# A graph network on one core: the attention's mask moved from GpSimd to ScalarE, and the spread row of destination numbers sent one group earlier

## What was changed

ScalarE makes the mask, as relu(HIDE - HIDE x count), in four pieces per block, after its first four copies of the block two before; GpSimd no longer does. VectorE waits for each piece. In the message passes SyncE's step for group g sends the spread row of group g+1 instead of that of g; the first two are sent ahead of the loop.

```diff
-                def step(g, u, n):
+                def spread(g, u, n):
+                    if n is not None:
+                        sp.wait_ge(pick_ready[u], n)
+                        sp.nop(nofuse=True)
+                    sp.dma_start(rel_row[:, u, :], rel_tab[bass.ds(g, 1), :].broadcast_to([3 * WIN, TG * P])
+                                 ).then_inc(rel_ld[u], 16)
+
+                def step(g, u, n, ahead):
                     if n is not None:
                         for q in range(PAIRS):
                             sp.wait_ge(gathered[u][q], n * 32)
                             sp.nop(nofuse=True)
                     sp.dma_start(idx_st[:, u, :], idx[bass.ds(g * P, P), :]).then_inc(idx_ld[u], 16)
-                    if n is not None:
-                        sp.wait_ge(pick_ready[u], n)
-                        sp.nop(nofuse=True)
-                    sp.dma_start(rel_row[:, u, :], rel_tab[bass.ds(g, 1), :].broadcast_to([3 * WIN, TG * P])
-                                 ).then_inc(rel_ld[u], 16)
+                    if ahead is not None:
+                        spread(g + 1, 1 - u, ahead)
                     at_row = window(sp, g)
...
-                step(0, 0, None)
-                step(1, 1, None)
-                with sp.Fori(1, BODIES) as j:
+                def both(j, more):
                     for u in range(2):
-                        step(2 * j + u, u, p * BODIES + j)
+                        step(2 * j + u, u, p * BODIES + j, p * BODIES + j + u if u == 0 or more else None)
                         store_counts(l, p, 2 * j + u - 2, u)
+
+                spread(0, 0, None)
+                spread(1, 1, None)
+                step(0, 0, None, None)
+                step(1, 1, None, p * BODIES + 1)
+                with sp.Fori(1, BODIES - 1) as j:
+                    both(j, True)
+                both(BODIES - 1, False)
...
-            for b in range(NB):
-                pool.wait_ge(cnt_ld[b % 2], 16 * (b // 2 + 1))
-                pool.nop(nofuse=True)
-                if b >= 2:
-                    pool.wait_ge(s_min, 4 * (b - 1))
-                    pool.nop(nofuse=True)
-                for c0, c1 in ((0, 2 * SC), (2 * SC, NC)):
-                    gp.tensor_scalar(mask[:, b % 2, c0:c1], cnt[:, b % 2, c0:c1], 0.0, BIG / 2,
-                                     ALU.is_equal, ALU.mult).then_inc(mask_done, 1)
...
+            def hide(b, i):
+                j, n = PAIRSC[i]
+                if i == 0:
+                    act.wait_ge(cnt_ld[b % 2], 16 * (b // 2 + 1))
+                    act.nop(nofuse=True)
+                    if b >= 2:
+                        act.wait_ge(s_min, 4 * (b - 1))
+                        act.nop(nofuse=True)
+                here = slice(j * SC, (j + n) * SC)
+                nc.scalar.activation(mask[:, b % 2, here], cnt[:, b % 2, here], ACT.Relu, scale=-HIDE,
+                                     bias=big_c[0:BLK, :]).then_inc(mask_done, 1)
+
+            for b in range(2):
+                for i in range(4):
+                    hide(b, i)
             for k in range(len(EXP_PARTS)):
                 exponents(0, k)
             for b in range(NB):
                 for j in range(TURNS):
                     back(b, j)
+                    if b + 2 < NB and j < 4:
+                        hide(b + 2, j)
                     if b + 1 < NB and j >= TURNS - len(EXP_PARTS):
                         exponents(b + 1, j - (TURNS - len(EXP_PARTS)))
...
             def lowest(b, i):
                 j, n = PAIRSC[i]
-                if i < 2:
-                    v.wait_ge(mask_done, 2 * b + i + 1)
-                    v.nop(nofuse=True)
+                v.wait_ge(mask_done, 4 * b + i + 1)
+                v.nop(nofuse=True)
                 v.wait_ge(s_ps, 4 * b + i + 1)
                 v.nop(nofuse=True)
```

More of the change, by code:

```diff
@@ L22 @@
 BIG = 3.0e38
+HIDE = 1.0e33
 EPS = 1e-5
@@ L78, in build @@
         eps_c = sb("eps_c", [P, 1])
+        big_c = sb("big_c", [P, 1])
         dst0 = sb("dst0", [P, TILES])
@@ L751, in _ @@
             v_.memset(ones16[:, :], 1.0)
+            v_.memset(big_c[:, :], HIDE)
             v_.memset(eps_c[:, :], EPS).then_inc(const_done, 1)
```

## The computation

```python
for _ in range(2):
    edge_feat = concat([h[src], h[dst]])
    messages = mlp2(edge_feat, msg_W1, msg_b1, msg_W2, msg_b2)
    att = sigmoid(mlp2(edge_feat, att_W1, att_b1, att_W2, att_b2))
    aggregated = segment_sum(messages * att, dst)
    h = mlp2(concat([h, aggregated]), upd_...) + h + global_repr
x = layernorm(x + h)

q, k, v = x @ Wq + bq, x @ Wk + bk, x @ Wv + bv
s = sum(q[dst] * k[src], -1)
m = segment_max(s, dst)
e = exp(s - m[dst])
w = e / segment_sum(e, dst)[dst]
agg = segment_sum(w[:, None] * v[src], dst)
x = layernorm(x + relu(where(deg > 0, agg, v) @ Wl + bl))
```

## Baseline

| what | value |
|---|---|
| median of 3 runs | 2907.0 us (2905.54 to 2914.24) |
| profiled execution | 2918.23 us, span 2916.4 us |
| busy: PE, DVE, ACT, POOL | 1981.2, 2112.0, 997.0, 1857.6 us |
| chain that ended last, largest entry | DMA rel_row<-rel_tab, 25% of the span |
| message passes | about 140 to 1160 us and 1220 to 2240 us |
| attention's blocks | about 2340 to 2890 us |
| ScalarE exponent of 125x1000 in the attention | 1.128 us |
| ScalarE copy of 125x500 in the attention | 0.572 us |

### Its profile

The page is one execution under the profiler, slowest core; times in us unless marked ns, Lnnn a source line. Parts: engine busy times, 40 slices in busy tenths (PEclk is TensorE's granted clock), DMA queues, the critical chain, the costliest instruction groups (busy, mean ns, idle before and its releaser), DMA issues.

```text
span 2916.4 us, 51416 instructions
## 1 busy us (share of the span) xinstructions
PE 1981.2 (68%) x9382; PEld 1211.3 (42%) x9382; DVE 2112.0 (72%) x7954; ACT 997.0 (34%) x2818; POOL 1857.6 (64%) x1661
## 2 busy tenths in 40 slices
PE   3566666666776666667766676676667777767666
PEld 1233334333443333234433343344344455555555
DVE  4677777777777777577777777777777556677775
ACT  1333333333333333333333333333333222333233
POOL 5477777777777776177777777777777334454443
PEclk8777777777667777976777767767876888888888
DMA  2555555555554554355555555555555112111120
GB/s 81 162 151 149 146 149 149 152 149 147 145 153 143 149 146 130 130 147 153 154 152 148 151 152 149 152 152 154 150 149 144 49 48 82 65 73 71 63 89 30
DMA packets 219101, 372.50 MB, mean 128 GB/s; under 512 B 71182, under 2 KB 139634, under 8 KB 215922
## 3 DMA queue, kind: packets, MB, share of 16 engines
q0 software_dynamic: 75264, 205.62, 25.2%
q1 hardware_dynamic: 143783, 166.23, 17.7%
HBM read 313.28 MB, written 58.39 MB: 127 GB/s over the span
## 4 chain that ended last, share of the span: by engine, by line
DMA 27%; DVE 21%; issue 14%; ACT 13%; PE 12%; SPq 8%; DVEq 3%; POOL 2%; ACTq 1%; POOLq 0%
DMA rel_row<-rel_tab 25%; ACT arena L638 7%; DVE junk L914 5%; PE psum_main L1344 5%; DVE arena L897 4%; SPq L372 3%; DVE arena L1076 3%; SPq L387 3%; ACT csb L627 2%; DVEq L288 2%; DVE arena L1100 2%; PE scat L1369 2%; ACT arena L633 2%; PE psum_main L1358 2%; ACT arena L703 1%
## 5 line engine op out<-in xcount | busy, mean ns | idle before, releaser
L543 POOL DMA_INDIRECT arena<-A_tab,idx_st x1568 | 1520.9, 970 | 610.6 <-issue 473.9
L1209 PE MATMUL psum_main<-bwin,oht 126*128 126x256 bf16 x1568 | 362.3, 335 | 637.8 <-DVE arena L897 310.9
L1220 PE MATMUL scat<-arena,oh 128*42 128x129 f32 x3136 | 697.8, 404 | 20.9 <-ACT arena L638 20.4
L1220 PEld LDWEIGHTS scat<-arena,oh 128*42 128x42 f32 x3136 | 519.3, 180 | 201.5 <-issue 159.4
L897 DVE TENSOR_TENSOR arena<-arena,psum_main 128x512 f32<-128x512 f32 x784 | 531.6, 678 | 17.4 <-DMA arena<-A_tab,idx_st 17.4
L638 ACT ACTIVATE arena<-arena 128x128 f32<-128x128 f32 x1568 | 501.0, 391 | 36.2
L579 POOL TENSOR_SCALAR arena<-arena 125x896 bf16<-125x896 f32 (+1 forms) x50 | 279.0, 5594 | 350.1 <-DMA arena<-C_tab 350.1
L1209 PEld LDWEIGHTS psum_main<-bwin,oht 126*128 126x128 bf16 x1568 | 105.4, 104 | 831.3 <-DVE arena L897 486.0
L633 ACT ACTIVATE arena<-lg,attb 128x4 f32<-128x4 f32 x392 | 117.9, 301 | 910.1 <-DVE junk L914 910.1
L937 DVE TENSOR_SCALAR arena<-iota_c,keys 128x392 bf16<-128x392 bf16 x1176 | 398.2, 339 | 0.0
L914 DVE SCALAR_TENSOR_TENSOR junk<-arena,psum_main 128x128 bf16<-128x128 f32 x1568 | 382.3, 280 | 6.9
(11 more groups left out here) (203 smaller groups left out, 1799.0 us busy)
## 6 DMA issues: line engine op xcount, KB each, us to landing
rel_row<-rel_tab SPq DMA_DIRECT2D x196, 252.0 KB
C_tab<-csb SPq DMA_DIRECT2D x196, 196.0 KB
arena<-C_tab SPq DMA_DIRECT2D x25, 1531.2 KB
arena<-A_tab,idx_st POOLq DMA_INDIRECT x1568
bwin<-B_tab SPq DMA_DIRECT2D x588, 21.0 KB
B_tab<-arena SPq DMA_DIRECT2D x52, 192.0 KB, 1.9
A_tab<-arena SPq DMA_DIRECT2D x52, 128.0 KB, 1.7
idx_st<-in_idx SPq DMA_DIRECT2D x196, 4.0 KB
```

Source lines behind the costliest of these rows:

```text
L543: gp.indirect_dma_start(arow[:, u, t, :], None, A_tab, bass.IndirectOffsetOnAxis(ap=idx_st[:, u, t:t + 1], axis=0)).then_inc(gathered[u][t ...
L1209: ins = mm(bank[q][:, place:place + 2 * D], oht[:, u, t * P:(t + 1) * P], bwin[:, u, :], start=True, stop=True)
L1220: ins = mm(scat[u][0:WIN, 0:D + 1], oh[:, u, t, :], relu[:, u, t, :], start=(t == 0), stop=(t == TG - 1))
```

## Timing with the edit

New time over old: 1.048, so slower.

The changed kernel takes 3051.95 us (median of 4 runs, 3048.24 to 3053.30) against 2910.43 us of the kernel before, measured on the same chip: 1.048 times as long (95% interval 1.0469 to 1.0498), 141.5 us more. The profiled execution took 3048.24 us with a span of 3046.4 us; before it was 2916.4 us, so the two traces differ by 130 us.

The account below looks back on a forecast made before the run. GpSimd's row fetches were taken to pace the message passes, and ScalarE's wait for the load of counts to lengthen attention blocks. Sum: 2907 - 70 + 140 = about 2977 us, 8 in 10 between 2930 and 3025.

Parts of the forecast that it names:

- The direction and its cause: Whole kernel: slower, chance 0.87, because in the attention ScalarE sits out the load of counts with the next six copies behind it.
- The price of a block: Attention: a block becomes 2.4 + 14.1 + some 12 us, about 28.5 against 22.2; over 23 blocks +145 us.
- restart: Attention: some 12 us from the landed load of counts to the next block's first transposes.
- The end and the start of the attention: Attention: the last two blocks, free of masks, and the changed start give back about 5 us.
- the attention's total: Attention: +145 us over 23 blocks, less about 5 given back, makes +140 us.
- The gain that the mask's move promised: Attention: VectorE's 7.54 us operation beside GpSimd's mask goes away; two blocks took 44.4 us, the one without stall 16.1.
- the gain of the message passes: Message passes: 15.9 us of index waits in 400 go, 4% or about 80 us over 1,020 us, 70 expected.

## Review

### Why the time went up, and which step of the prediction failed

The prediction expected 2977 us; the changed kernel took 3051.95 us.

**The direction and its cause were right.** The prediction said that ScalarE, which now makes the mask of block b+2 right after its first copy of block b, would sit out the load of those counts, which is only sent when block b has been multiplied. That is the main cause of the slowdown. ScalarE waits 347.1 us for these loads, TensorE 307.7 us for ScalarE's copies, and from the first to the last copy of the attention 711.7 us pass instead of 553.0. With the same mask work placed where its counts had been asked for a block earlier, the wait was 10.2 us, the attention 370.0 us and the kernel 2708.92 us instead of 3051.95. With half of each load left out, the time from a load's issue to the mask fell by 5.74 us on average, and the block by 5.96.

**The price of a block was a little low, and luck made up for it.** The forecast was 2.4 us to the load, 14.1 us of load and 12 us of restart, 28.5 us over 23 blocks against 22.2, so +145 us. In the trace these 23 blocks average 2.2, 14.3 and 13.4 us, together 29.95, against 22.6 before: +169 us. The restart, the stretch from the landed counts to the next block's first transposes, was the term set too short. The end and the start of the attention gave back 25 us where the forecast had 5: the 24th block fell from 23.7 to 14.6 us, and the way from the last fetch to the first copy from 100.6 to 86.6 us. So the attention's total, forecast at +140 us and measured at +158.7 - 14.0 = +145, is close because an error of 24 us in the blocks and one of 20 us in what is given back nearly cancel.

**The gain that the mask's move promised was real, and hidden.** Before, GpSimd's mask held VectorE up, an operation of 0.29 us taking 7.54. Without mask on GpSimd and without the wait, a block takes 14.8 us, less than the 16.1 us of the block without a stall in the kernel before. That block still had TensorE on a slowed clock at its start (its first four score products took 2.73 us, the next four of the same size 1.67); with the pauses gone the granted clock in the stage is 1.00, where it was 0.86 in the kernel before and 0.79 in the changed one.

**The failed step is the gain of the message passes.** The prediction saw rightly that GpSimd's fetches set the pace and that the 283.8 us of waiting for the spread row would mostly turn into waits for gathered rows (225.2 us). It then took a fetch as fixed at 0.97 us, with 0.30 us to the next, and counted the waits for indices between fetches as gain: 80 us, of which it expected 70. The idle time did fall, by 57 us. But the fetch is not fixed: it grew from 970 to 995 ns, 40 us over 1568 fetches, and the last fetch started only 14.8 us earlier. The missing 55 us are nearly all of the 60 us by which the +130 us between the two traces passes the forecast +70: 40 of them are the longer fetches, the rest idle time that did not go. With the spread row alone sent ahead the kernel took 2901.82 us instead of 2909.97, with fetches of 994 ns.

**Why the fetch grew.** A fetch that starts while VectorE is comparing in SBUF is held: it took 1.13 us on average where 0.3 us or more of the scatter's comparison was left, up to 1.27 us in single cases, and 0.946 us where no comparison ran. Before the change VectorE waited for the row, and 58 of 196 groups had such a start. With the row early VectorE waits for GpSimd's own rows, so its step mostly lies at the same place against the fetches, and there were 159. The amount of comparing is not what counts: making this matrix twice left the fetch at 989 ns and the time 9 us lower. Moving it by half a microsecond brought the fetches to 978 ns and the kernel with the row ahead from 2901.82 to 2876.00 us, which shows the cause for this comparison. By the traces it holds 16 of the 40 us of growth. Another 15 us lie at fetches that start in the comparison that reads the spread row, and 9 us at those of the edge counts; these two were not moved, so their share is read from the traces and not tried.

This fits the Trainium skill, SBUF — State Buffer, section "Who interferes with whom": VectorE and GpSimd share a pair of ports, and where both want it the one that issues first holds it for the whole instruction. The trace agrees in both directions: VectorE's 0.29 us operation took 7.54 us behind GpSimd's mask and ended with it, and GpSimd's 0.95 us fetch took 1.14 us behind VectorE's comparison. The same section of the Trainium skill infers that an element-by-element operation on two SBUF inputs does not hold up the making of a fetch's descriptors, because it takes only the read side. The scatter's comparison is one of that form, and the fetches behind it were stretched from 0.946 to 1.13 us. Here the measurement decides.

**What stays open.** The way from the last fetch to the attention's first copy takes 86.6 us in the changed kernel and 100.6 us in the one before (101.2 with the row alone sent ahead). The trace shows where most of the 14.0 us lie: seven sums of VectorE in that stretch take 14.4 us before, one of them 7.57 us beside GpSimd's mask, and 4.3 us after. That the mask on GpSimd is the whole of it was not tried by itself. Nor was it tried to keep the other two comparisons away from the fetches' starts.

### What to carry to other kernels

Work moved to another engine takes its waits along: an engine that runs its program in order must not meet a semaphore of a long load ahead of the work that others wait for, so place the moved piece where its data has long been asked for. Before moving it, read from the timeline when the load is sent and when it lands, not only how long the piece takes. And the duration of an instruction on the pacing engine is a figure of one schedule: if VectorE and GpSimd disturb each other, taking away a wait shifts who meets whom. Moving one operation by half a microsecond was worth some 25 us here.

### What the runs showed of the hardware that was not expected

- GpSimd's indirect fetch takes 0.946 us alone and 1.13 us on average, at most 1.27, when it starts with 0.3 us or more left of VectorE's scatter comparison on SBUF data; VectorE's additions and products that read PSUM left it at 0.95.
- The load of 1.5 MB of counts takes 14.30 us on average from issue to the first use, half of it 8.56. While one runs (2623 to 2640 us) the 16 DMA engines are busy 29% on average and move 107 GB/s; why they are not busier was not examined.
- The granted clock of TensorE was 1.00 (2.4 GHz) over a stage of 350 us in which it was busy 94%, and 0.79 in one of 550 us with pauses of 12 to 14 us in each block.
